# A masked 3x3 depthwise convolution: the first tiles of the last batch without GpSimd, three loads at the change of batch, output buffers and stores in another order

**Trace summary.** The page is one execution under the profiler, slowest core; times in us unless marked ns, Lnnn a source line. Parts: engine busy times, 40 slices in busy tenths (PEclk is TensorE's granted clock), DMA queues, the critical chain, the costliest instruction groups (busy, mean ns, idle before and its releaser), DMA issues.

```text
span 1249.9 us, 8171 instructions
## 1 busy us (share of the span) xinstructions
PE 988.7 (79%) x2586; PEld 460.4 (37%) x2586; DVE 899.3 (72%) x740; ACT 861.3 (69%) x855; POOL 178.5 (14%) x93
## 2 busy tenths in 40 slices
PE   0003999896879898899598889898959889998885
PEld 0003544342333543444243354344424345443331
DVE  0000888894787878779487878878947877988886
ACT  6888878642676778854375777884346668998884
POOL 0000000000000000000000000000000004987885
PEclk9999999998899999999799999999979998999998
DMA  9999999999999999999999999999999993999998
GB/s 398 424 422 421 388 415 427 426 427 425 427 426 426 406 395 427 427 426 427 426 426 427 426 381 405 427 428 427 427 426 427 426 425 151 406 423 424 423 420 357
DMA packets 70699, 514.57 MB, mean 412 GB/s; under 512 B 7936, under 2 KB 8704, under 8 KB 9088
## 3 DMA queue, kind: packets, MB, share of 16 engines
q1 hardware_dynamic: 42864, 312.71, 60.3%
q10 hardware_dynamic: 27792, 201.34, 38.3%
HBM read 312.69 MB, written 201.33 MB: 411 GB/s over the span
## 4 chain that ended last, share of the span: by engine, by line
DMA 69%; ACT 11%; DVE 9%; PE 7%; issue 2%; SPq 1%; ACTq 0%; DVEq 0%
DMA out_dram<-outs 33%; DMA slots<-x_dram 29%; PE tile_ps L627 7%; DMA out_dram<-slots 7%; ACT outs L500 6%; DVE outs L792 6%; ACT slots L455 3%; DVE outs L814 2%; ACT outs L499 1%; SPq L366 1%; DVE slots L795 0%; DVE tile_ps L792 0%; ACT slots L542 0%; ACT tile_ps L512 0%; ACT tile_ps L452 0%
## 5 line engine op out<-in xcount | busy, mean ns | idle before, releaser
L627 PE MATMUL tile_ps<-slots,mats 128*128 128x510 f32 (+3 forms) x1764 | 761.7, 589 | 105.1 <-DVE outs L814 103.7
L792 DVE SCALAR_TENSOR_TENSOR outs<-slots,taps,outs 128x1020 f32<-128x1020 f32 (+1 forms) x432 | 553.8, 1282 | 181.6 <-ACT outs L500 170.9
L627 PEld LDWEIGHTS tile_ps<-slots,mats 128*128 128x128 f32 x1764 | 335.7, 194 | 523.9 <-issue 517.7
L455 ACT ACTIVATE slots<-slots 128x2048 f32<-128x2048 f32 x184 | 349.5, 1899 | 91.6 <-DMA slots<-x_dram 91.5
L500 ACT ACTIVATE outs<-slots,weights_sb,taps 128x2040 f32<-128x2040 f32 x144 | 298.5, 2073 | 0.0
L499 ACT ACTIVATE outs<-weights_sb 128x8 f32<-128x8 f32 x144 | 30.5, 212 | 244.5 <-DMA out_dram<-outs 233.5
L627 PE MATMUL tile_ps<-slots 128*128 128x510 f32 (+3 forms) x410 | 169.6, 565 | 18.1 <-ACT slots L520 9.4
L814 DVE TENSOR_TENSOR outs<-outs,tile_ps 128x1024 f32<-128x1024 f32 x144 | 174.9, 1215 | 6.6 <-PE tile_ps L627 6.0
L409 POOL TENSOR_SCALAR_AFFINE_SELECT mats<-taps 128x128 f32<-128x128 f32 x27 | 12.6, 486 | 918.5 <-PE tile_ps L627 555.1
L627 PE MATMUL tile_ps<-weights_sb 128*48 128x144 f32 x164 | 26.3, 315 | 118.3 <-ACT tile_ps L452 111.0
L627 PEld LDWEIGHTS tile_ps<-slots 128*128 128x128 f32 x410 | 75.5, 190 | 110.6 <-issue 108.9
(11 more groups left out here) (49 smaller groups left out, 136.5 us busy)
## 6 DMA issues: line engine op xcount, KB each, us to landing
slots<-x_dram SPq DMA_DIRECT2D x283, 1024.0 KB, 19.7
out_dram<-outs ACTq DMA_DIRECT2D x168, 1024.0 KB, 9.4
out_dram<-slots ACTq DMA_DIRECT2D x23, 1024.0 KB, 16.5
slots<-x_dram SPq DMA_DIRECT2D x7, 2048.0 KB, 28.3
out_dram<-slots ACTq DMA_DIRECT2D x2, 512.0 KB, 7.4
halo<-x_dram SPq DMA_DIRECT2D x12, 64.0 KB, 21.1
weights_sb<-weights_dram SPq DMA_DIRECT2D x1, 461.5 KB, 24.4
```

Source lines behind the costliest of these rows:

```text
L455: act.activation(x_t, x_t, ACT.Copy, accum_out=to).then_inc(pooled, 1)
L627: return nc.tensor.matmul(out_ap, lhsT, rhs, start=start, stop=stop)
L792: return V.scalar_tensor_tensor(o, xr, tap(n, k), o, ALU.mult, ALU.add)
```

**Timings so far.**

- time, median of 3 runs: 1247.76 us (1247.56 to 1250.56)
- time of the profiled execution: 1251.67 us
- its span: 1249.9 us
- PE (TensorE matmul) busy: 988.7 us, 79%
- DVE (VectorE) busy: 899.3 us, 72%
- ACT (ScalarE) busy: 861.3 us, 69%
- POOL (GpSimd) busy: 178.5 us, 14%
- moved by DMA: 514.57 MB, mean 412 GB/s
- chain that ended last: DMA 69%; ACT 11%; DVE 9%; PE 7%

**Reference program.**

```python
pooled = x.mean(axis=(2, 3))                      # x: (4, 192, 256, 256) float32
t = pooled @ w1.T                                 # w1: (48, 192)
t = gamma * (t - running_mean) * rsqrt(running_var + 1e-5) + beta
t = relu(t)
wt = (t @ w2.T + b2).reshape(b * 192, 1, 3, 3) * MASK
# MASK keeps the three weights of the row above and the one left of the centre
out = conv2d(x.reshape(1, b * 192, h, w), wt, padding=1, groups=b * 192) + bias
```

**Patch.**

- Of tiles 0 to 4 of the last batch, ScalarE puts tap 3 and the bias into PSUM, and VectorE adds taps 1, 0 and 2 in three passes. There is no z and no GpSimd work for them.
- The z buffers are the slots of tiles 2, 3 and 4, taken when these are done; the matrices of group 1 and 2 lie in the slots of tiles 2 and 3, and those of group 0 in the buffers of the batches before.
- The three slots that were z buffers are loaded with the first three tiles to be read again, at the end of the batch before. The other repeated tiles go to slots in the order in which they come free, at turns that begin with tiles 0 and 1.
- The extra output buffers are the slots of tiles 6, 8 and 10, and join at tiles 8, 10 and 12. Up to tile 7 there are three output buffers.
- Tiles 0 to 4 are stored in their own turn, and the later ones a turn after it (one sooner than before).

```diff
 FIRST_L = NT - TPB
-ZS = LEAD
-XO = 3
+KL = 21
+NF = 5
+Z_OF = (2, 3, 4)
+X_OF = (6, 8, 10)
+X_FROM = (8, 10, 12)
+ZS, XO = len(Z_OF), len(X_OF)
 TOP = 2
-LIVE = S - ZS - XO
+AGAIN_L = TPB - KL
+FREE_L = S - KL
 HI = 64
 KH = GPB * TAPS // 2
...
+def keep_of(b):
+    return KL if b == B - 1 else KEEP
+def last_places():
+    left = [(i + 1) % S for i in range(KL, S)]
+    out = [(s, FIRST_L - FREE_L + k) for k, s in enumerate(left)]
+    slot_l = {i: (i + 1) % S for i in range(KL)}
+    for j in range(AGAIN_L):
+        slot_l[KL + j] = out[j][0] if j < FREE_L else None
+    for i in range(TPB):
+        if i not in Z_OF + X_OF and len(out) < AGAIN_L:
+            slot_l[KL + len(out)] = slot_l[i]
+            out.append((slot_l[i], FIRST_L + i))
+    return out
+PLACES_L = last_places()
 def place(b, i):
-    if b == B - 1 and i >= KEEP:
-        return 1 + XO + (i - KEEP) % LIVE
+    if b == B - 1 and i >= KL:
+        return PLACES_L[i - KL][0]
     return (i + 1) % S
...
-def other(m):
+def last_in_ring(b, k):
+    return LEAD + k + (TPB - keep_of(b) - LEAD - 1 - k) // PASS * PASS
+def other(b, m):
+    if b == B - 1:
+        return KL + m
     return {HELD - KEEP: TPB - 1, OTHERS - 1: HELD}.get(m, KEEP + m)
 def late_turn(j):
-    return FIRST_L + XO + j * 3 // 2
+    k = j - FREE_L
+    return PLACES_L[j][1] if k < 5 else FIRST_L + X_OF[-1] + 1 + (k - 5) * 5 // 3
+def latest_of(b):
+    return LATEST + keep_of(b) - KEEP
+def out_places():
+    order, table = list(range(OUT)), []
+    for k in range(TPB):
+        p = OUT + X_FROM.index(k) if k in X_FROM else order.pop(0)
+        order.append(p)
+        table.append(p)
+    return table
+OUT_L = out_places()
...
                 at[b * TPB + BUSY + k].append(("pass", b + 2, k))
-    for j in range(OTHERS):
-        at[late_turn(j)].append(("again", B - 1, j))
+    for j in range(AGAIN_L):
+        at[max(late_turn(j), FIRST_L - 1)].append(("again", B - 1, j))
     return before, at
...
                 return n % OUT
-            return (n - FIRST_L) % (OUT + XO)
+            return OUT_L[n - FIRST_L]
         def out_buf(n):
             k = out_place(n)
-            return outs[:, k * FREE:(k + 1) * FREE] if k < OUT else slot(place(B - 1, k - OUT))
+            return outs[:, k * FREE:(k + 1) * FREE] if k < OUT else slot(place(B - 1, X_OF[k - OUT]))
         def stores_of(k, n):
...
             return sum(16 if m < NT - 1 else 32 for m in range(n) if out_place(m) == k)
         def z_buf(n):
-            return slot(place(0, KEEP + (n - FIRST_L) % ZS))
+            return slot(place(B - 1, Z_OF[(n - FIRST_L - NF) % ZS]))
         def last_mat(g, j):
-            lo = place(0, KEEP + g) * FREE + j * P
+            if g == 0:
+                return mats[:, (3 * (FIRST_L // TPG) + j) % MATS, :]
+            lo = place(B - 1, Z_OF[g - 1]) * FREE + j * P
             return slots[:, lo:lo + P]
...
             b, i = n // TPB, n % TPB
-            return LANDS["keep", b, i] if i < KEEP else LANDS["again", b, i - KEEP]
+            return LANDS["keep", b, i] if i < keep_of(b) else LANDS["again", b, i - keep_of(b)]
         def above(n):
...
                 if m >= FIRST_L:
-                    sp.wait_ge(z_made, m - FIRST_L + 1)
+                    if m - FIRST_L >= NF:
+                        sp.wait_ge(z_made, m - FIRST_L - NF + 1)
                     if not below:
                         sp.wait_ge(ps_full, m + 1)
...
             def last_matrix(g, j):
                 gp.wait_ge(taps_set, TAPS_SET * (B - 1) + (TAPS_SET if g else 1))
-                gp.wait_ge(done, FIRST_L - LEAD + g + 1)
+                if g:
+                    gp.wait_ge(done, FIRST_L + Z_OF[g - 1] + 1)
+                    gp.wait_ge(edge_done, FIRST_L + Z_OF[g - 1] + 2)
+                else:
+                    gp.wait_ge(ps_full, FIRST_L)
                 k = g * TAPS + LAST_TAPS[j]
                 gp.affine_select(out=last_mat(g, j), in_=taps[:, (B - 1) % 2, k:k + 1].to_broadcast([P, P]),
...
-            for n in range(FIRST_L, NT - 1):
-                ob, zb, k = out_buf(n), z_buf(n), n - FIRST_L
+            for n in range(FIRST_L + NF, NT - 1):
+                ob, zb, k = out_buf(n), z_buf(n), n - FIRST_L - NF
                 gp.wait_ge(z_made, k + 1)
...
                 s, lands = LANDS[what]
-                i = other(m) if kind == "pass" else m
+                i = other(b, m) if kind == "pass" else m
                 act.wait_ge(landed[s], lands)
                 to = sums[:, i // TPG, i % TPG:i % TPG + 1]
...
+                i, k = n % TPG, n - FIRST_L
+                if k < NF:
                     act.wait_ge(done, n + 1)
                 else:
-                    act.wait_ge(top_done, n - FIRST_L + 1)
-                    act.wait_ge(z_added, n - FIRST_L + 1)
+                    act.wait_ge(z_added, k - NF + 1)
+                if k >= 0:
+                    act.wait_ge(top_done, k + 1)
                 act.dma_start(out_g[n // TPG][:, i * FREE:(i + 1) * FREE], out_buf(n))\
                    .then_inc(stored[out_place(n)], 16)
...
                 act.wait_ge(done, n - 1)
-                act.activation(tile_ps[n % 2][:, TOP * W:], xt(n)[:, (TOP - 1) * W:FREE - W], ACT.Copy, scale=tap(n, 1))\
-                   .then_inc(started, 1)
+                if n < FIRST_L + NF:
+                    left_taps(n, tile_ps[n % 2], TOP, ROWS, started)
+                else:
+                    act.activation(tile_ps[n % 2][:, TOP * W:], xt(n)[:, (TOP - 1) * W:FREE - W], ACT.Copy,
+                                   scale=tap(n, 1)).then_inc(started, 1)
             def top_last(n):
...
-                if OUT <= k < OUT + XO:
-                    act.wait_ge(edge_done, n - OUT + 2)
-                    act.wait_ge(done, n - OUT + 1)
-                    act.wait_ge(z_made, k - OUT + 1)
+                if k in X_FROM:
+                    d = X_OF[X_FROM.index(k)]
+                    act.wait_ge(edge_done, FIRST_L + d + 2)
+                    act.wait_ge(done, FIRST_L + d + 1)
+                    act.wait_ge(z_made, d - NF + 1)
                 else:
                     act.wait_ge(stored[out_place(n)], stores_of(out_place(n), n))
             def z_last(n):
-                g, k, z, x_n = n % TPB // TPG, n - FIRST_L, z_buf(n), xt(n)
+                g, k, z, x_n = n % TPB // TPG, n - FIRST_L - NF, z_buf(n), xt(n)
                 if k < ZS:
-                    act.wait_ge(done, FIRST_L)
+                    act.wait_ge(done, FIRST_L + Z_OF[k] + 1)
+                    act.wait_ge(edge_done, FIRST_L + Z_OF[k] + 2)
                 else:
                     act.wait_ge(z_added, k - ZS + 1)
-                if n % TPG < ZS:
+                if n % TPG < ZS or k < ZS:
                     act.activation(rows(z, TOP, ROWS, 0, 1), bias_sb[:, g:g + 1].to_broadcast([P, ROWS - TOP]), ACT.Copy)
                 act.activation(rows(z, TOP, ROWS, 1, W), rows(x_n, TOP, ROWS, 0, W - 1), ACT.Identity, scale=tap(n, 3),
...
                     top_last(n)
-                    z_last(n + 1)
+                    if n + 1 >= FIRST_L + NF:
+                        z_last(n + 1)
                 elif not last_of_batch:
                     start(n + 1)
...
-                    if n - 2 >= FIRST_L:
-                        store(n - 2)
+                    if n < FIRST_L + NF:
+                        store(n)
+                    elif n > FIRST_L + NF:
+                        store(n - 1)
                 elif last_of_batch:
                     hidden(b + 1)
...
                         seed_last(n + 1)
-                        z_last(n + 1)
                         set_taps(b + 1, 1)
                         set_taps(b + 1, 2)
                 else:
                     store(n)
-            store(NT - 2)
             store_end(NT - 1)
...
                 dve.wait_ge(started, n + 1)
+                if k < NF:
+                    add_tap(ps[:, TOP * W:], x_n[:, (TOP - 1) * W:FREE - W], n, 1).then_inc(first_tap1, 1)
+                    dve.wait_ge(first_tap1, k + 1)
                 add_tap(rows(ps, TOP, ROWS, 1, W), rows(x_n, TOP - 1, ROWS - 1, 0, W - 1), n, 0).then_inc(seed_tap0, 1)
-                if OUT <= k < OUT + XO:
-                    dve.wait_ge(edge_done, n - OUT + 2)
-                    dve.wait_ge(z_made, k - OUT + 1)
+                if k in X_FROM:
+                    d = X_OF[X_FROM.index(k)]
+                    dve.wait_ge(edge_done, FIRST_L + d + 2)
+                    dve.wait_ge(z_made, d - NF + 1)
                 else:
                     dve.wait_ge(stored[out_place(n)], stores_of(out_place(n), n))
```

More of the change, by code:

```diff
@@ L105, in steps @@
     for b in range(B - 1):
-        todo = [("pass", b + 1, m) for m in range(LEAD, OTHERS)]
+        todo = [("pass", b + 1, m) for m in range(LEAD, TPB - keep_of(b + 1))]
         todo += [("again", b, j) for j in range(OTHERS - MIXED) if KEEP + j != HELD]
         late = [("again", b, j) for j in range(OTHERS - MIXED, OTHERS)]
```

(39 more changed lines are left out.)

**After the run.** The kernel needs nearly the same time, 0.49% less.

The kernel after takes 1245.49 us (median of 20 executions, 1240.73 to 1248.65). The kernel before, run as often on the same chip, takes 1251.07 us (1246.92 to 1256.08; the three executions told ahead lay at the low end of this). The ratio, from executions run in turn, is 0.9951, with a 95% interval of 0.9940 to 0.9962: faster by 0.49%, which is 6.1 us of 1251.07 us (the two medians differ by 5.6 us). Forecast were 9.3 us.

A forecast was written before the change was run, and what follows sets the result against it. Transfers were taken to bound the kernel: of 21.9 us lost at the batch change 13 come back, less 3 to 4 us of buffer waits, so 1247.8 less 9.3 gives 1238.5 us, range 1232.5 to 1245.0 us.

The forecast's parts named there:

- the transfers bound the kernel and the hole was the place to win: Change to the last batch: transfers, near 425 GB/s nearly everywhere else, drop as low as 0, losing 21.9 us.
- three loads of 1 MiB bring 7.4 us: End of batch 2: three loads, 2.5 us each at 425 GB/s, can leave as its last tiles finish, filling 7.4 us.
- the first store leaves near 1049 us and tiles 0 to 4 take 5.53 us each: Last batch's start: store 0 leaves near 1049 us, not 1055.02; one more 1.81 us VectorE pass makes 3.72 us tiles 5.53.
- 6 to 9 us of transfer time stay lost and 13 of 21.9 us come back: Between 1065 and 1080 us, with the dip before 1040 us, transfers lack work for 6 to 9 us; 13 us return.
- 3 to 4 us go to waits for buffers: Last batch: only three buffers hold outputs up to tile 8, so some are waited for, taking off 3 to 4 us.
- slower was possible only if computing held the batch, then by 5.7 us: Last batch, if held by computing and output buffers: VectorE's 5.7 us are added, about 1253.5 us; slower by over 0.3%: chance 0.05.

**Why the direction was right and the gain too high.**

**The main cause of the outcome: 6.1 us were gained (ratio 0.9951, 0.9940 to 0.9962) because the transfers lost less time around the change of batch, 15.2 us instead of 20.5 us against a full rate of 425 GB/s (from 8 us before to 50 us after VectorE's first pass in the last batch), so that VectorE waited 5.3 us instead of 18.7 us for output buffers in the last batch; the added passes took 9.1 us of VectorE's time back.** Around the change itself (to 20 us after that pass) the loss fell by 13.9 us (18.6 to 4.7 us). 8.6 us of this were given back in the 30 us after it (1.9 to 10.5 us), where VectorE, with a third pass in each of five tiles, finished a tile and let a store of 2.5 us go only every 5.57 us, and no load was due. With that pass left out the later hole shrank to 3.1 us and the kernel ran at 0.9918 of the time before (0.9885 to 0.9950, four executions). With the three loads put after the first tiles the ratio was 1.0002, and with the stores at their old turns (that of tile n - 2 in turn n) 1.0009.

*That the transfers bound the kernel and the hole was the place to win: right for the kernel before, and for the place.* There VectorE waited 18.7 us for output buffers in the last batch, and the full stretches run at 418 to 424 GB/s. In the kernel after and in four variants of it the change in lost transfer time and the change in the time agree within 2.5 us. But after the change the last batch is no longer held by the transfers alone: VectorE went 134.1 us without a wait for them, to tile 33 of 48, and waited 5.3 us in the rest. The Trainium skill, page "Perfetto Trace Analysis", section "Roofline", says that a single active core is bounded by its 16 DMA engines at about 435 GB/s; the traces agree, at 425 GB/s, about 2% below it.

*That three loads of 1 MiB bring 7.4 us: right in kind, a little high.* With these loads issued only at tiles 8, 10 and 11 of the last batch, where the transfers are full or nearly so, the kernel took 1251.01 us, 0.51% of it, or 6.4 us, more than with them at the change. What was not foreseen is that they need not be at the change: at tiles 2, 3 and 4 the ratio was 0.9968 (0.9951 to 0.9985), not told apart from 0.9951 (0.9940 to 0.9962). The Trainium skill, page "DMA: Bandwidth & Descriptors", section "Rules for kernel authors", says that spreading transfers over several issuing engines brings no bandwidth, since they all run on the same 16 DMA engines; the traces agree: loads issued by SyncE alone ran at 421 GB/s over 80 us of the first batch, and beside stores issued by ScalarE both together at 420 to 423 GB/s over 130 us of the last one.

*That the first store leaves near 1049 us and tiles 0 to 4 take 5.53 us each: right in the pace, by luck in the first time.* The store left at 1049.77 us, but the batch had begun 2.5 us later than in the trace before; counted from VectorE's first pass it left after 6.2 us, and 8 us had been forecast. The tiles took 5.57 us.

*That 6 to 9 us of transfer time stay lost and 13 of 21.9 us come back: this step failed.* It is the term that was mis-sized. Counted in slices of 5.7 us, as the 21.9 us had been, the kernel after still loses 15.1 us, so 6.8 us came back. The estimate did not set what each slow tile gives the transfers against how long it takes: a store of 2.5 us in 5.57 us. The loads that tiles 0 and 1 let go were issued by 1055.3 us and the next came at 1075.24 us, so from 1063.6 to 1073.6 us the transfers ran at only 175 and 157 GB/s (two windows of 5 us) and lost 6 us there, and 4 to 5 us more until stores and loads had filled up again at 1093 us. The 4.7 us still lost around the change itself are the rest. The Trainium skill, page "Perfetto Trace Analysis", section "Optimization Strategy", says that a kernel can have several regimes with a different most-contended engine in each, and that interleaving them can help. The traces agree in half: with the three loads among the slow tiles the second hole shrank from 10.5 to 2.2 us, but the one at the change grew from 4.7 to 11.9 us, and the time was no shorter (1246.36 and 1245.49 us).

*That 3 to 4 us go to waits for buffers, as only three hold outputs in the first tiles: the reason was wrong.* VectorE met no wait for an output buffer in the tiles with three buffers, nor up to tile 32; three are enough there when each tile is stored in its own turn. With the stores at their old turns it waited 4.6 us in tiles 3 and 7. The 5.3 us that it did wait came in tiles 33 and later, and are less than the 18.7 us before. The two errors partly cancel: with 6.8 us in place of 13, and nothing taken off for buffers, the sum gives 6.8 us of gain; measured were 6.1 us.

*That slower was possible only if computing held the batch, then by 5.7 us: the condition came half true, and its price did not follow.* VectorE was 5.8 us later at the end of tile 4 (27.8 us after its first pass, 22.0 us before the change), and it did hold the batch for the next 106 us, at 3.71 us a tile. Yet its part of the batch became shorter, 193.8 us instead of 199.4 us, because the waits that it lost were more than the passes that it gained. The last batch took 202.2 us instead of 208.9 us.

*The time itself.* 1238.5 us was counted from 1247.76 us, the median of three executions; over 20 of them the kernel before takes 1251.07 us. That is 3.3 us of the distance between 1238.5 and 1245.49 us, and the term above is the rest.

What stays open is how the gain divides between the two limits. The run without the third passes takes VectorE's work and the later hole away together, and no run here speeds up the transfers alone; by VectorE's waits in the one trace, fuller transfers could give the kernel after at most some 5 us more in this batch (an estimate).

**What to carry to other kernels.**

When transfers set the time, add up the time in which they lack work over the whole stretch that a change touches, tile by tile: what is issued, how long it moves, and when the next issue can come. Filling a hole pays in full only if what fills it does not open another; here a VectorE pass of 1.8 us in five tiles opened one of 8.6 us. Do the same sum for the engine that feeds the transfers, its work and its waits: once its waits are short (18.7 us before, 5.3 us after), its own work is the limit. And spare loads count about the same anywhere in a hole (ratio 0.9951 and 0.9968 in two places) and nothing in a full stretch (1.0002).

**What the runs showed that was not expected.**

With VectorE's third passes in place, two parts of the change were worth nothing each without the other: the ratio was 1.0002 without the early loads, 1.0009 without the sooner stores, and 0.9951 with both. In the second case VectorE also met a new wait, 4.6 us for output buffers.

VectorE reached 29.08 busy us in 30 while the transfers fell to 276 GB/s, then ran on to tile 32 with one pause of 0.22 us beside transfers that had come back to 420 GB/s: two limits close to each other took turns, and VectorE's share of busy time on the page (72% and 73%) does not show it.
